# A new attention stage, written-out index transfers and a third row buffer in a transformer block with a routed feed-forward part

### What does this kernel compute?

```python
def attention(q, ctx):            # wq, wk, wv, wo; mask over the 64 keys
    qh, kh, vh = heads(q @ wq.T), heads(ctx @ wk.T), heads(ctx @ wv.T)
    att = softmax(where(mask, qh @ kh.T / sqrt(16), -inf))
    return merge(att @ vh) @ wo.T

def experts(z):
    probs = softmax(z @ w_router.T)
    topw, topi = top_k(probs, 2);  topw = topw / sum(topw)
    down = (silu(z @ w_gate[e].T) * (z @ w_up[e].T)) @ w_down[e].T
    return sum over the two experts e of a token: topw[e] * down

x = x + attention(layernorm(x), ctx)
x = x + experts(layernorm(x))
```

### What was edited?

The exponential moves behind the turn: `turn_p` turns the shifted scores, and `exps` writes the exponential from PSUM straight into `pt`. The sums are products: `sum_heads` multiplies `pt` with a matrix of ones, `invert` takes reciprocals, and `spread` multiplies them out to all rows of a head; GpSimd's `widen` and VectorE's `sums` go. Scores, maximum, shift, turn and exponential work on halves of 8 heads. The weight split works on halves too; that of the last two experts moves behind the attention stage. The order of every engine's loop is new. In the expert stage GpSimd's loop is written out, the indices are read in place, there are three row buffers (`ZS`), and gathers are issued six tiles ahead in the written order. The diff is cut to its core; many lines that go stand only in the listing above.

```diff
+ZS = 3
...
-            def widen(g, j):
...
-            for g in range(-3, G + 1):
-                widen(g, 0)
-                widen(g, 1)
-                scales(g - 1)
-                widen(g, 2)
-                roots_z(g - 1)
-                widen(g, 3)
-                roots_x(g + 3)
...
+            for g in range(1, G):
+                roots_x(g)
+            for g in range(G - 1):
+                roots_z(g)
+                scales(g)
+            scales(G - 1)
...
+            def gather(t):
+                if t >= ZS:
+                    pool.wait_ge(tz_prod, t - ZS + 1)
                 pool.indirect_dma_start(
...
+                    out=z_in[:, t % ZS], out_offset=None, in_=z_rows,
+                    in_offset=bass.IndirectOffsetOnAxis(ap=g_idx[:, t:t + 1], axis=0),
+                    bounds_check=N - 1, oob_is_err=False).then_inc(gathered[t % ZS], 16)
+            def add_rows(t):
                 pool.wait_ge(y_ready, t + 1)
+                if t:
+                    pool.wait_ge(added[(t - 1) % 2], 16 * ((t - 1) // 2 + 1))
                 pool.indirect_dma_start(
...
+                    out=out, out_offset=bass.IndirectOffsetOnAxis(ap=s_idx[:, t:t + 1], axis=0),
+                    in_=y_out[:, t % 2], in_offset=None, bounds_check=N - 1, oob_is_err=False,
+                    compute_op=ALU.add).then_inc(added[t % 2], 16)
...
+            for t in range(ZS):
+                gather(t)
             down_scales()
...
             weights_in_tiles(0, whi16[:])
             weights_in_tiles(1, wlo)
...
-            with pool.Fori(1, LOOPS - 1) as r:
-                pool_tile(2 * r + 1, 1, r, r)
-                pool_tile(2 * r + 2, 0, r, r + 1)
...
+            for t in range(ZS, ZS + 3):
+                gather(t)
+            pool.wait_ge(idx_ready, 2)
+            for t in range(TILES):
+                if t + ZS + 3 < TILES:
+                    gather(t + ZS + 3)
+                add_rows(t)
...
-            def exps(g, j):
+            def exps(g, j, c):
                 n = g * GT + j
...
-                act.activation(s_buf[:, j % 2], s_buf[:, j % 2], ACT.Exp).then_inc(p_ready, 1)
...
-            def move_pt(g, j):
...
+                act.wait_ge(pt_prod, 2 * n + c + 1)
                 if g:
                     act.wait_ge(o_prod, g * KC)
...
+                act.activation(pt[:, 4 * c:4 * c + 4, j * P:(j + 1) * P],
+                               ps_p[:, c].rearrange("p (a n) -> p a n", a=4), ACT.Exp).then_inc(pt_ready, 1)
...
+            def high(e, half):
                 act.wait_ge(scale_ready, e // 2 + 1)
                 if e:
...
+                    act.wait_ge(lo_done, 2 * e)
+                act.activation(gu_k(gu_part(e, 0), half), gu_k(gu_raw(e), half), ACT.Copy,
+                               scale=wscale[:, e:e + 1]).then_inc(hi_done, 1)
+            @of_group
+            def highs(g, i, half):
+                if g < G - 1:
+                    high(2 * g + i, half)
+            for g in range(-2, G + 2):
+                exps(g - 1, 3, 0)
+                exps(g - 1, 3, 1)
+                move_z(g - 2)
+                highs(g - 2, 0, 0)
+                move_lt(g - 2)
+                if g < G:
+                    squares(g - 1, 1, 0)
+                move_o(g - 1, 0)
+                exps(g, 0, 0)
+                move_o(g - 1, 1)
+                highs(g - 2, 0, 1)
                 move_x(g + 1)
...
+                exps(g, 0, 1)
+                if g < G:
+                    squares(g - 1, 1, 1)
+                    shorten(g - 1)
+                highs(g - 2, 1, 0)
+                exps(g, 1, 0)
+                exps(g, 1, 1)
+                if g < G - 1:
+                    squares(g, 0, 0)
+                    squares(g, 0, 1)
+                highs(g - 2, 1, 1)
                 move_q(g + 1)
...
+                exps(g, 2, 0)
+                norm_x(g + 2)
+                exps(g, 2, 1)
+                norm_z(g - 1)
+            for i in range(2):
+                for half in range(2):
+                    squares(G - 1, i, half)
             shorten(G - 1)
...
+            for half in range(KC):
+                high(E - 2, half)
...
+                if 0 < t <= KC:
+                    high(E - 1, t - 1)
...
+            def shift(g, j, c):
 
                 n = g * GT + j
...
+                of_half = slice(HC * c, HC * (c + 1))
+                dve.wait_ge(s_prod, 2 * n + c + 1)
+                ps3 = ps_s[:, c].rearrange("p (h k) -> p h k", h=HC)
+                dve.tensor_reduce(mx[:, j % 2, of_half], ps3, AX.X, ALU.max).then_inc(mx_ready, 1)
+                dve.wait_ge(mx_ready, 2 * n + c + 1)
                 if n >= 2:
...
+                    dve.wait_ge(pt_prod, 2 * (n - 2) + c + 1)
+                dve.tensor_tensor(s_buf[:, j % 2].rearrange("p (h k) -> p h k", h=H)[:, of_half], ps3,
+                                  mx[:, j % 2, of_half].unsqueeze(2).broadcast_to([P, HC, S2]),
                                   ALU.subtract).then_inc(s_shifted, 1)
 
             @of_group
-            def sums(g, j):
...
+            def invert(g):
+                dve.wait_ge(sum_prod, g + 1)
+                if g == 0:
+                    dve.wait_ge(const_done, CONST_C)
+                else:
+                    dve.wait_ge(spread_prod, g * KC)
+                dve.reciprocal(rinv, ps_a[:, 0, 0:P]).then_inc(rinv_short, 1)
+                dve.wait_ge(rinv_short, g + 1)
+                dve.tensor_tensor(rinv_of_tile, rinv.unsqueeze(1).broadcast_to([P, GT, P]),
+                                  tile_of_row.unsqueeze(2).broadcast_to([P, GT, P]), ALU.mult)\
+                    .then_inc(rinv_ready, 1)
...
+            def low(e, half):
+                dve.wait_ge(hi_done, 2 * e + half + 1)
+                dve.scalar_tensor_tensor(gu_k(gu_part(e, 1), half), gu_k(gu_raw(e), half), wscale[:, e:e + 1],
+                                         gu_k(gu_part(e, 0), half), ALU.mult, ALU.subtract).then_inc(lo_done, 1)
+            @of_group
+            def lows(g, i, half):
+                if g < G - 1:
+                    low(2 * g + i, half)
...
+            def last_norm():
+                roots(dve, G - 1, 1)
+                dve.wait_ge(root_ready[1], G)
+                dve.wait_ge(zt_prod, (G - 1) * GT)
+                dve.wait_ge(z_stored[(G - 2) % 2], 16 * (G // 2))
+                for j in range(GT // 2, GT):
+                    dve.tensor_scalar(z_s[:, j], x_s[:, G - 1, j], newton[:, 1, 1, j:j + 1],
+                                      newton[:, 1, 3, j:j + 1], ALU.mult, ALU.add).then_inc(z_ready, 1)
+            for g in range(-2, G + 2):
+                shift(g, 0, 0)
+                lows(g - 3, 1, 0)
+                shift(g, 0, 1)
+                lows(g - 3, 1, 1)
+                invert(g - 1)
                 move_logits(g - 2)
...
                 divide(g - 1, 0)
...
+                shift(g, 1, 0)
                 divide(g - 1, 1)
...
+                lows(g - 2, 0, 0)
+                shift(g, 1, 1)
+                lows(g - 2, 0, 1)
                 add_x(g - 1)
...
-            low(G - 1, 0)
-            move_logits(G - 1)
+                stats_x(g + 3)
+                shift(g, 2, 0)
+                if g == G:
+                    last_norm()
+                if g < G:
+                    move_norms(g - 1)
+                shift(g, 2, 1)
+                shift(g, 3, 0)
+                shift(g, 3, 1)
...
+            move_norms(G - 1)
...
-            low(G - 1, 1)
+            for half in range(KC):
+                low(E - 2, half)
...
+                pe.matmul(ps_s[:, c], qt2[:, g % 2, c, j * P:(j + 1) * P],
+                          k_block[:, g // GB, c].rearrange("p h k -> p (h k)"), start=True, stop=False)
+                pe.matmul(ps_s[:, c].rearrange("p (h k) -> p h k", h=HC), ident16[:], keys,
+                          start=False, stop=True).then_inc(s_prod, 1)
+            @of_group
+            def turn_p(g, j, c):
                 n = g * GT + j
...
+                pe.wait_ge(s_shifted, 2 * n + c + 1)
                 if n:
...
+                    pe.wait_ge(pt_ready, 2 * (n - 1) + c + 1)
+                for a in range(4):
+                    last = pe.transpose(ps_p[:, c, a * P:(a + 1) * P],
+                                        s_buf[:, j % 2, (4 * c + a) * P:(4 * c + a + 1) * P], ident[:])
+                last.then_inc(pt_prod, 1)
+            @of_group
+            def sum_heads(g):
+                pe.wait_ge(pt_ready, 2 * (g + 1) * GT)
+                if g == 0:
+                    pe.wait_ge(const_done, CONST_C)
+                if g < G - 1:
+                    pe.wait_ge(qt_ready, (g + 2) * KC)
+                else:
+                    pe.wait_ge(x1_ready, g * GT)
                 for a in range(PAIRS):
...
+                    for j in range(GT):
+                        last = pe.matmul(ps_a[2 * H * j:2 * H * (j + 1), 0, 0:P], sum_of_pair[:, a],
```

(154 more changed lines are left out.)

202 lines of the change are left out of this document (27 added, 175 removed).

### Where does the old version spend its time?

One profiled execution on the slowest core, in us unless ns is written; L12 is line 12 of the kernel. 1 busy time (PEld: TensorE's weight loads), 2 busy tenths in 40 slices (PEclk: granted clock), 3 DMA queues, 4 the chain that ended last, 5 costly groups with the idle time before them and its releaser, 6 DMA issues.

```text
span 472.2 us, 8720 instructions
## 1 busy us (share of the span) xinstructions
PE 369.9 (78%) x2335; PEld 241.2 (51%) x2335; DVE 268.4 (57%) x506; ACT 224.1 (47%) x343; POOL 192.3 (41%) x332
## 2 busy tenths in 40 slices
PE   3679985993974752168979799999999999999960
PEld 2244542562452531136546476777766666666540
DVE  4576874785693458958747444444444444444420
ACT  2346874975774566836545233333333333333310
POOL 4231333024015010584455456555555555555331
PEclk9989997898795565569999899999999999999995
DMA  9992011011010026614444557767556555656630
GB/s 297 423 425 120 0 47 44 0 46 44 0 47 23 22 89 268 267 34 85 85 67 84 76 90 107 107 97 107 97 103 107 104 104 101 106 106 102 88 54 0
DMA packets 73330, 49.25 MB, mean 104 GB/s; under 512 B 58992, under 2 KB 69488, under 8 KB 72272
## 3 DMA queue, kind: packets, MB, share of 16 engines
q1 hardware_dynamic: 65376, 38.80, 31.3%
q0 software_dynamic: 7488, 9.32, 12.5%
q10 hardware_dynamic: 432, 0.66, 0.4%
HBM read 26.31 MB, written 9.31 MB: 75 GB/s over the span
## 4 chain that ended last, share of the span: by engine, by line
PE 58%; DVE 13%; issue 8%; DMA 7%; POOL 6%; ACT 5%; ACTq 0%; POOLq 0%; DVEq 0%; SPq 0%
PE psum L1357 26%; PE psum L1193 5%; DMA region_b<-z_rows,g_cur 4%; PE psum L1372 4%; PE psum L1373 4%; PE psum L1374 4%; DVE mx L865 2%; POOL newton L378 2%; PE psum L1221 2%; PE psum L1342 2%; PE psum L1178 2%; PE psum L1240 1%; PE psum L1376 1%; DVE region_a L869 1%; PE psum L1259 1%
## 5 line engine op out<-in xcount | busy, mean ns | idle before, releaser
L1357 PE MATMUL psum<-gu,region_b 128*128 x936 | 149.3, 317 | 6.1 <-issue 2.2
L1357 PEld LDWEIGHTS psum<-gu,region_b 128*128 128x128 f16 x936 | 90.0, 99 | 58.2 <-issue 11.6
L560 POOL DMA_INDIRECT out<-xn,s_cur x39 | 62.2, 1595 | 89.3 <-DVE xn L1086 44.9
L1077 DVE SCALAR_TENSOR_TENSOR region_b<-psum,uinv_tile,region_b 128x352 f32<-128x352 f32 x78 | 45.1, 583 | 81.1 <-PE psum L1357 81.1
L794 ACT ACTIVATE region_b<-psum,inv_tile 128x352 f32<-128x352 f32 x78 | 43.1, 553 | 80.7 <-PE psum L1357 80.7
L543 POOL DMA_INDIRECT region_b<-z_rows,g_cur x39 | 44.4, 1139 | 33.9 <-POOL g_cur L540 32.9
L1193 PE MATMUL psum<-region_a 128*128 128x512 f32 x64 | 36.0, 646 | 12.2 <-ACT region_a L658 6.2
L786 ACT ACTIVATE region_b<-psum 128x256 f16<-128x256 f32 x39 | 14.9, 383 | 60.4 <-PE psum L1342 60.4
L804 ACT ACTIVATE region_b<-region_b 128x704 f16<-128x704 f32 x39 | 30.7, 787 | 9.7 <-DVE region_b L1077 9.7
L473 POOL COPY rinv_w<-rinv 128x256 f32<-128x256 f32 x16 | 6.4, 398 | 65.9 <-DVE rinv L882 65.9
L912 DVE SCALAR_TENSOR_TENSOR gu<-gu,wscale 128x2816 f16<-128x2816 f32 x8 | 25.2, 3150 | 13.2 <-ACT gu L721 13.1
(11 more groups left out here) (208 smaller groups left out, 650.0 us busy)
## 6 DMA issues: line engine op xcount, KB each, us to landing
gu<-in_w_gu SPq DMA_DIRECT2D x8, 1408.0 KB, 19.8
region_a<-in_w_dn SPq DMA_DIRECT2D x8, 768.0 KB, 9.2
region_b<-in_x SPq DMA_DIRECT2D x4, 512.0 KB, 6.9
out<-region_b SPq DMA_DIRECT2D x4, 512.0 KB, 2.9
z_rows<-z_s SPq DMA_DIRECT2D x4, 512.0 KB, 2.9
region_b<-z_rows,g_cur POOLq DMA_INDIRECT x39, 2.9
out<-xn,s_cur POOLq DMA_INDIRECT x39
z_s<-region_b SPq DMA_TRANSPOSE x20
```

The source lines that it names most:

```text
L560: pool.indirect_dma_start(out=out, out_offset=bass.IndirectOffsetOnAxis(ap=s_cur[:, s:s + 1], axis=0), in_=y_out[:, s], in_offset=None, bo ...
L1077: dve.scalar_tensor_tensor(hid[:, c * CW:(c + 1) * CW], pg[:, 2 + c, 0:CW], uinv_tile[:, bass.ds(t, 1)], gate[:, c * CW:(c + 1) * CW], ALU ...
L1357: last = pe.matmul(pg[:, c, 0:CW], z[:, k], gu[:, bass.ds(e, 1), part, k, c * CW:(c + 1) * CW] .rearrange("p o n -> p (o n)"), start=(k == ...
```

### What were the times without the change?

| | before |
|---|---|
| median of 3 runs | 472.37 us (471.77 to 474.53) |
| the profiled execution: time, span | 473.93 us, 472.2 us |
| busy: TensorE, VectorE, ScalarE, GpSimd | 369.9, 268.4, 224.1, 192.3 us |
| mean granted TensorE clock | 0.888 |
| 60 to 95 us: TensorE, VectorE, ScalarE busy; granted clock | 26.45, 23.73, 24.91 us of 35; 0.85 |
| 160 to 190 us: the same | 13.95, 21.00, 19.51 us of 30; 0.56 |
| 320 to 380 us: the same | 59.19, 28.54, 22.80 us of 60; 1.00 |

### What was predicted before the run?

Waits between engines, in a chain closing once per 512-token group (37.3 us), were taken to bound attention. Three repeats 18 us, first group 4, routing 3 and expert stage 5 made 30 us less: 442 us, range 428 to 458.

### What happened to the run time?

Run time went down by 8.4%.

The changed kernel takes 433.56 us (431.43 to 435.31, 4 runs), where the kernel before took 472.95 us in the same sitting: 0.916 of it, with a 95% interval of 0.911 to 0.922, so 39.4 us less. Forecast were 442 us, 30 us less.

What follows compares the result with a forecast made beforehand.

Steps and rivals of the forecast that it cites:

- From the residual sum through GpSimd: Attention stage, per group: weight scales, GpSimd's fixed-order wait and the long L378 step leave the chain, forecast 6.1 us less.
- scales: Attention stage, GpSimd: seven weight-scale steps of about 0.23 us move behind the Newton steps, some 1.7 us less per group.
- the fixed order: Attention stage: GpSimd no longer sits in its fixed order waiting for a softmax sum, 1.69 us less per group.
- the drawn-out step: Attention stage, GpSimd's L378: takes 2.95 us where its like take 0.2; VectorE's weight split is now halved and issued elsewhere.
- The sums: Attention stage, VectorE: one sum of exponentials standing before the residual sum leaves the chain, 1.2 us less per group.
- The rest of the group: Attention stage, turn to next residual sum: no gain counted except the sum; products and halves give back perhaps 1.3 us.
- the four gains: Attention chain, per group: sum 1.2, weight scales 1.7, fixed-order wait 1.69 and the long L378 step, together 7.3 us.
- The first group: Attention stage, first group, where scores, maximum and shift alternate: the halves gain perhaps 4 us.
- three repeats: Attention stage: the gain of some 6 us per group counted three times, making 18 us.
- The way to the routing: Behind attention: one whole VectorE weight split of 3.15 us leaves the path to the routing, 3 us less.
- The expert stage: Expert stage: three buffers and earlier gathers remove most of TensorE's 5.3 us of gather waits, 5 us; index copies gain nothing.
- The strongest way to the other side: Attention and routing: ScalarE delays last exponentials, period stays 37 us, routing waits for squares: 478 us; slower by over 1%: 0.04.

### Why was the prediction right on the main cause and off in its terms?

The forecast was 30 us less (442 us, range 428 to 458), and 39.4 us were measured. The main cause is what it named: a chain that closes once per group of 512 tokens, through the residual sum, GpSimd's Newton steps, ScalarE's normalisation and TensorE's turn of the normalised rows, set the period of the attention stage, and the change shortened it until TensorE itself became the bound of a period. The period fell from 37.3 to 27.8 us, with TensorE busy for 55.1 of 55.3 us, and the attention stage by 34.5 us. With the chain made longer again in the changed kernel (20.8 us from residual sum to normalised rows, where 10.8 are needed now and 17.0 were before) the period went back to 37.9 us and the kernel to 460.8 us. So the length of this chain sets the period once it is long enough; in the kernel before TensorE stood still for 4.2 and 4.3 us at its end in two groups. With the products that add the mask left out (6.9 us of TensorE's time) the changed kernel took 5.9 us less and its first period 1.1 us less. TensorE is not the only bound, though: in the second period it waits for VectorE's subtraction, and with these products left out that period rose from 24.7 to 26.1 us.

The period is two ways laid end to end. Before, they were 20.3 us from the turn to the next residual sum and 17.0 us from there to the normalised rows; now they are 14.7 and 10.8 us, and 2.4 us are to spare.

**From the residual sum through GpSimd: forecast 6.1 us less per group (scales 1.7, the fixed order 1.69, the drawn-out step 2.75), measured 6.2** (17.0 to 10.8 us). The pieces were right, but the match is partly luck: the scales took 2.1 us, a copy of 0.5 us on GpSimd went that wasn't counted, and ScalarE now takes up the normalisation 0.8 us later. The drawn-out step had the cause that its length suggested. In the kernel before:

```profile
107.09 3.15 DVE L912 SCALAR_TENSOR_TENSOR gu<-gu,wscale 128x2816 f16<-128x2816 f32 x1 [2.25 <-ACT gu L721]
107.37 2.94 POOL L378 TENSOR_TENSOR newton<-newton 128x4 f32<-128x4 f32 x1
```

A GpSimd step of 0.2 us that starts inside VectorE's weight split ends with it, at 110.31 where the split ends at 110.24 us. The Trainium skill, "SBUF — State Buffer", section "Who interferes with whom", says that a VectorE instruction with two SBUF inputs contends with a GpSimd instruction that reads SBUF, that the contention is an exclusive lock, and that the order of issue decides which of the two is blocked. By that rule the step loses what is left of the split, and the trace agrees: 2.87 us of the split were left, and the step took 2.94. The split reads `gu` twice. In the new order no split runs from 86.98 to 91.43 us, where the Newton steps are.

**The sums: forecast 1.2 us per group, too much for the period.** With the old sums cut to one key, the kernel before fell by 6.0 us, for 17 us of VectorE's work, but its period only by 0.6 us. The sum did stand ahead of the residual sum on VectorE, yet TensorE's projection, which the residual sum adds, ended only 0.4 us before it began (97.41 and 97.80 us):

```profile
93.79 3.62 PE L1240 MATMUL psum<-region_a 128*128 128x256 f32 x16
...
97.80 1.35 DVE L895 TENSOR_TENSOR region_b<-region_b,psum 128x256 f32<-128x256 f32 x4
```

**The rest of the group: this step failed.** The prediction added the four gains to 7.3 us, took 1.3 us off for the products and the halves, and left the other half of the period, from the turn to the next residual sum, as it was but for the sum. That half fell from 20.3 to 14.7 us. What was missed is TensorE's own way from the turn to the end of the projection, 19.9 us before and 15.0 now. Of it, 1.9 us were short waits behind the turn, for ScalarE and VectorE, which the new order fills with other work. The remaining 3.0 us are near what the clock cost (the work in this stretch changed too): the price of a wait for TensorE is not only the wait. In the kernel before, stretches around the turn at 77.48 us (busy times of TensorE, its weight loads, VectorE, ScalarE and GpSimd, then granted clock, DMA share, GB/s):

```profile
70.00:77.40 7.40, 2.42 (x6) 0.87 (x6) 6.67 (x5) 2.81 (x7) 4.92 (x11) 0.93 0.00 0
77.40:86.90 9.50, 7.47 (x39) 3.92 (x40) 2.48 (x2) 7.20 (x12) 0.00 (x0) 0.52 0.16 55
86.90:97.80 10.90, 10.90 (x61) 7.45 (x60) 9.72 (x11) 10.71 (x18) 0.40 (x1) 1.00 0.00 0
```

TensorE had been busy for 2.42 of 7.4 us, and for the next 9.5 us it had half its clock (0.52, the lower level of 1.2 GHz). Four pieces of the chain of waits show the price: the turn took 1.98 us and takes 0.87, the first `heads` 1.93 and 1.00, the turns behind it 1.05 where the same work one step later took 0.59, the first scores 1.25 and 0.86. That is some 2.9 us per group. From 69.0 to 83.6 us the changed kernel has a clock of 1.00.

**The first group: forecast 4 us from the halves, measured 10.7** from the first scores to the first turn (58.1 to 47.4 us). TensorE's waits for the subtraction in it fell from 5.9 to 0.4 us, so the halves were sized about rightly there; but the chain through GpSimd lies in this stretch too (its drawn-out step took 2.93 us at 70.11 us), and the prediction counted that chain in three repeats only. Nor are the halves a matter of the first group alone. With VectorE's part of the scores done by whole tiles again, the changed kernel took 482.1 us, 48.5 more, and TensorE waited 36.8 us for subtractions. In an order that sends the scores of one tile right behind those of the tile before, every group needs the halves. They cost VectorE 5.0 us (39.0 us for maximum and subtraction before, 44.0 after), which the room beside TensorE hides only in part: with 19 us of sums added to VectorE the changed kernel took 8.2 us more.

**The way to the routing: forecast 3 us less, measured 1.3 us more** (26.2 and 27.5 us from the last router products to the first expert product). This step failed. The weight split of 3.15 us that should leave the path stood in the chain of waits, but beside it TensorE was turning the last logits and ended only 0.2 us earlier:

```profile
176.58 3.15 DVE L912 SCALAR_TENSOR_TENSOR gu<-gu,wscale 128x2816 f16<-128x2816 f32 x1 [2.78 <-ACT gu L721]
...
179.05 0.48 PE L1277 MATMUL psum<-ident,zt 128*128 128x128 f32 x1 [0.40 <-ACT zt L695]
...
183.59 0.29 DVE L999 TENSOR_TENSOR m<-small 128x128 f16<-128x128 f32 x1
...
184.02 0.26 PE L1317 MATMUL psum<-m,before 128*128 128x128 f16 x1 [4.50 <-DVE m L999]
```

And in the kernel after the first product of the routing stands behind the squares of the last weights, which ScalarE now does last:

```profile
151.18 0.29 DVE L985 TENSOR_TENSOR m<-small 128x128 f16<-128x128 f32 x1
...
153.00 0.18 PE L1265 MATMUL psum<-wsq,ones 128*128 128x4 bf16 x1 [5.80 <-ACT wsq L691]
...
153.10 0.27 PE L1331 MATMUL psum<-m,before 128*128 128x128 f16 x1
```

From the mask `m` to its product it was 0.1 us and is 1.6 us now. Only the traces bear on this term; no kernel was run for it.

**The expert stage: forecast 5 us, measured 12.8** with that part alone put into the kernel before (11.6 us of it from the first expert product on). The step that failed is the reading of 5.3 us of waits as the whole price. The tenth tile, counted from the first, came 9.6 us earlier with the gathers ahead: TensorE's idle time up to it fell from 11.2 to 3.9 us and its busy time from 56.4 to 54.1. Around the longest wait, for a gather that landed 6.2 us after its issue, the granted clock was 0.75 (264.5 to 271.4 us). As forecast, the steady tiles gained nothing from the index copies: about 6 us each before and after.

**The strongest way to the other side** was that ScalarE would hold up the last exponentials and the period stay at 37 us, and that the routing would wait for the squares that now stand last. The first did not come: the period is 27.8 us. The second did, at 1.5 us. That the first needs little to happen was seen in another way: a longer chain through GpSimd brought the old period back.

Not isolated are the share of the exponential's new place and that of the new order of each engine, and the slow clock apart from the waits ahead of it. Nor was the chain shortened alone in the old stage, so how much of the 34.5 us it would give there stays open.

### What carries over to other kernels?

Look for the chain that closes once per loop turn and add up its period before looking at busy shares: here no engine was full, and the gain ended where TensorE became full at 27.8 us per group. An instruction in a chain of waits gives back only what the next-latest path leaves: a split of 3.15 us here hid another path that ended 0.2 us earlier. Count a wait of TensorE at more than its length, since the work behind it may run at half the clock, as it did here for 9.5 us. Short steps on GpSimd belong where VectorE isn't running long instructions with two operands in SBUF, and transfers that feed a tile belong several tiles ahead, so that one that lands late holds up nothing.

### What did the runs show of the hardware?

- A GpSimd step of 0.20 us took 2.94 us inside a VectorE instruction of 3.15 us. Two such steps took 1.63 and 1.45 us inside instructions of 1.68 us, while one that started at the same moment as VectorE's (at 105.15 us with the long chain, at 107.09 us in the kernel before) took its usual 0.20 us.
- In the kernel before, after 2.42 us of work in 7.4 us, TensorE's granted clock was 0.52 for the next 9.5 us and then 1.00; the turn of eight 128 x 128 blocks took 1.97 us there and 1.04 us in the kernel after at 1.00.
- Of 34 gathers of 128 rows that were each issued some 2.7 us behind an addition, 31 landed after 2.8 to 3.7 us and three after 5.5 to 6.2 us. In the kernel after one took 7.1 us without a wait of TensorE.
